# Second layer: counts as TensorE's weights, value parts side by side as moving data

**Profile.** The page is one execution under the profiler, slowest core; times in us unless marked ns, Lnnn a source line. Parts: engine busy times, 40 slices in busy tenths (PEclk is TensorE's granted clock), DMA queues, the critical chain, the costliest instruction groups (busy, mean ns, idle before and its releaser), DMA issues. The chain is left out here.

```text
span 4621.6 us, 103887 instructions
## 1 busy us (share of the span) xinstructions
PE 3497.9 (76%) x32143; PEld 2940.4 (64%) x32143; DVE 3319.0 (72%) x8239; ACT 1864.9 (40%) x4498; POOL 2905.8 (63%) x1711
## 2 busy tenths in 40 slices
PE   3555307988988888889991359989889889899955
PEld 2545306777777777777770347767767767777645
DVE  8999728878888888888881477766666666666427
ACT  1011005545555555555550424444444444444513
POOL 0000076888888888888883068877888777788300
PEclk8777658999999999999995659999999999999977
DMA  9990116777777777777778655555555545555761
GB/s 167 304 132 0 43 22 134 137 134 145 139 134 139 137 135 138 136 135 136 138 139 129 122 103 83 81 81 77 81 81 79 80 75 79 78 82 82 90 126 28
DMA packets 678459, 503.84 MB, mean 109 GB/s; under 512 B 305948, under 2 KB 591012, under 8 KB 676296
## 3 DMA queue, kind: packets, MB, share of 16 engines
q0 software_dynamic: 256832, 174.75, 34.5%
q1 hardware_dynamic: 421092, 322.34, 29.1%
HBM read 283.21 MB, written 240.09 MB: 113 GB/s over the span
## 5 line engine op out<-in xcount | busy, mean ns | idle before, releaser
L707 POOL DMA_INDIRECT gcn_sums<-fl_sums,fl_to_i x864 | 1470.1, 1702 | 307.4 <-DMA gcn_sums<-fl_sums,fl_to_i 151.7
L1535 POOL DMA_INDIRECT gcn_sums<-shared,ds_to_i x752 | 1303.3, 1733 | 533.4 <-ACT shared L1787 319.9
L1742 PE MATMUL bank<-ds_counts,ds_parts 128*128 128x256 bf16 x3675 | 605.9, 278 | 0.0
L1811 ACT COPY ds_turned<-bank 128x1024 bf16<-128x1024 bf16 (+1 forms) x325 | 313.1, 963 | 602.1 <-PE bank L1727 503.7
L931 ACT COPY fl_sums<-bank 128x256 f32<-128x256 f32 x864 | 324.0, 375 | 558.0 <-PE bank L859 416.0
L1775 ACT CAST ds_counts<-bank 128x392 bf16<-128x392 f32 x800 | 382.7, 490 | 225.7 <-PE bank L1686 204.5
L744 DVE SCALAR_TENSOR_TENSOR fl_same<-fl_key_b,fl_pat,from_me 128x128 f32<-128x128 bf16 x864 | 374.1, 445 | 132.0 <-PE bank L859 110.2
L1762 PE MATMUL bank<-ds_turned,ds_now 128*128 128x512 bf16 (+1 forms) x1950 | 463.4, 375 | 0.0
L372 PE MATMUL bank<-places,row_hot 128*128 128x200 bf16 x1616 | 268.4, 293 | 254.3 <-DVE places L325 254.3
L1671 DVE TENSOR_TENSOR src_sums<-src_sums,bank 128x512 f32<-128x512 f32 (+1 forms) x325 | 213.3, 656 | 259.3 <-PE bank L1762 254.5
L1704 PE MATMUL bank<-shared 128*128 128x128 f32 x1504 | 307.7, 309 | 116.7 <-DVE attr_sums L1588 88.1
(11 more groups left out here) (236 smaller groups left out, 7786.0 us busy)
## 6 DMA issues: line engine op xcount, KB each, us to landing
fl_attrs<-in_edge_attr SPq DMA_DIRECT2D x108, 512.0 KB
shared<-in_edge_attr SPq DMA_DIRECT2D x186, 256.0 KB
fl_rel_b<-dst_offset SPq DMA_DIRECT2D x108, 256.0 KB
fl_key_b<-src_key SPq DMA_DIRECT2D x108, 256.0 KB
gcn_sums<-zeros SPq DMA_DIRECT2D x40, 640.0 KB
shared<-src_key SPq DMA_DIRECT2D x94, 256.0 KB
gcn_sums<-fl_sums,fl_to_i POOLq DMA_INDIRECT x864
near<-src_float SPq DMA_DIRECT2D x1, 12892.0 KB
```

Source lines behind the costliest of these rows:

```text
L707: nc.gpsimd.indirect_dma_start(out=d.tab_gcn[j % K], out_offset=bass.IndirectOffsetOnAxis(ap=to_i[:, (GPI * kk + gi) % 4, j:j + 1], axis=0 ...
L1535: nc.gpsimd.indirect_dma_start(out=d.tab_gcn[j % K].rearrange("n (two f) -> (n two) f", two=2), out_offset=bass.IndirectOffsetOnAxis(ap=to ...
L1742: ins = nc.tensor.matmul(row_bank[:, 0:2 * P], parts[:, tile, s, :], counts[:, h, tile, :, :].rearrange("p b q -> p (b q)"), start=(tile = ...
```

**Timings so far.**

| what | value |
|---|---|
| time, median of three (lowest to highest) | 4618.35 us (4617.26 to 4620.77) |
| the profiled execution | 4623.39 us, span 4621.6 us |
| busy over the span: PE, DVE, ACT, POOL | 76%, 72%, 40%, 63% |
| row products (L1742) in the whole stage | first at 2768.4 us, last at 4427.2 us |
| 3800 to 4000 us, busy: PE, DVE, ACT, POOL | 181.34, 134.07, 90.66, 156.72 us |
| 3800 to 4000 us, granted TensorE clock | 0.97 of full speed |

**Task.**

```python
msg_fwd = jnp.concatenate([H[heads], E], axis=1) @ W_fwd + b_fwd
msg_back = jnp.concatenate([H[tails], E], axis=1) @ W_back + b_back
msg_dst = jnp.concatenate([tails, heads])
messages = jnp.concatenate([msg_fwd, msg_back], axis=0)
agg = jax.ops.segment_sum(messages, msg_dst, num_segments=n)
```

**Change tried.** The row product is turned round. Before, the parts of one value tile were the weights, three times per counts tile, and the counts of both destination tiles (256 columns) moved; the sum came out as features by nodes. Now the counts of one destination tile are the weights, two times per counts tile, and the three parts side by side (384 columns) move, so each of two banks gets nodes by three times 128 features. VectorE adds the three parts with two reductions ahead of the last block's add, and TensorE turns the two results (float32, 128 x 128) into `back_bank` in the next pair of tiles, after its second block turn. ScalarE copies them to `row_stage` from there, one pair of tiles later than before. The two banks are taken from the back products, which have one bank now in place of two.

```diff
--- before.py
+++ after.py
@@ -1378,6 +1378,7 @@
         numbers = sb("numbers", [P, P], BF16)
         ident_b = sb("ident_b", [P, P], BF16)
         row_stage = sb("row_stage", [F, 2, 2 * P])
+        row_sums = sb("row_sums", [P, 2, F])
 
         rec = sb("rec", [P, 2, REC, J])
         later = sb("later", [P, J])
@@ -1399,7 +1400,7 @@
         key_p = key_words.bitcast(BF16).rearrange("p (h q j) -> p h q j", h=2, j=J)
         pat_f = pat[:].bitcast(F32)
 
-        pair_bank, row_bank, back_bank = d.bank[0:2], d.bank[2], d.bank[3:5]
+        pair_bank, row_bank, back_bank = d.bank[0:2], d.bank[2:4], d.bank[4]
         turn_bank = d.bank[5][:].bitcast(BF16)
         sum_bank, win_bank = d.bank[6], d.bank[7]
         B = len(pair_bank)
@@ -1410,8 +1411,8 @@
         pair_ready, pair_copied = sem("pair_ready"), sem("pair_copied")
         turn_ready, turn_copied = sem("turn_ready"), sem("turn_copied")
         back_ready, src_added = sem("back_ready"), sem("src_added")
-        row_ready, row_copied = sem("row_ready"), sem("row_copied")
-        row_stored = [sem(f"row_stored{h}") for h in range(2)]
+        row_ready, row_summed, row_turned, row_copied = sem("row_ready"), sem("row_summed"), sem("row_turned"), sem("row_copied")
+        row_free = [sem(f"row_free{h}") for h in range(2)]
         now_ready, store_turns = sem("now_ready"), sem("store_turns")
         rec_in = [sem(f"rec_in{h}") for h in range(2)]
         key_in = [sem(f"key_in{h}") for h in range(2)]
@@ -1485,6 +1486,7 @@
                     else:
                         sp.dma_start(attrs[:, u, :, :], d.edge_attr[group_at(g), :].rearrange("(p j) f -> p j f", j=J)[:, u * U:(u + 1) * U, :]).then_inc(attr_in[u], 16)
 
+            sp.sem_inc(row_free[1], 16)
             load_group(0, 0, -PG)
             for c in range(CHUNKS):
                 tiles = slice(c * CHUNK, (c + 1) * CHUNK)
@@ -1496,7 +1498,7 @@
             def store(t, h):
                 sp.wait_ge(row_copied, t + 1)
                 sp.sem_inc(store_turns, 1)
-                sp.dma_start(d.row_t[:, bass.ds(t * 2 * P, 2 * P)], row_stage[:, h, :]).then_inc(row_stored[h], 16)
+                sp.dma_start(d.row_t[:, bass.ds(t * 2 * P, 2 * P)], row_stage[:, h, :]).then_inc(row_free[h], 16)
 
             def load(i, h, beside, last):
                 t = 2 * i + h
@@ -1518,7 +1520,7 @@
 
             loop(sp, load, load_table)
             for h in range(2):
-                sp.wait_ge(row_stored[h], 16 * ((SUPER + 1 - h) // 2))
+                sp.wait_ge(row_free[h], 16 * ((SUPER + 1) // 2))
 
         @block.gpsimd
         def _(pool):
@@ -1665,10 +1667,15 @@
                     u = BLOCKS * t + b
                     n = wide(b) * P
                     here = src_sums[:, b * HB * P:b * HB * P + n]
+                    if b == BLOCKS - 1:
+                        dve.wait_ge(row_ready, t + 1)
+                        for half in range(2):
+                            nc.vector.tensor_reduce(row_sums[:, half, :], row_bank[half][:, 0:3 * F].rearrange("p (s f) -> p f s", s=3),
+                                                    AX_X, ALU.add).then_inc(row_summed, 1)
                     dve.wait_ge(back_ready, u + 1)
                     if not first:
                         dve.wait_ge(src_added, u - BLOCKS + 1)
-                    nc.vector.tensor_tensor(here, here, back_bank[(BLOCKS * h + b) % 2][:, 0:n], ALU.add).then_inc(src_added, 1)
+                    nc.vector.tensor_tensor(here, here, back_bank[:, 0:n], ALU.add).then_inc(src_added, 1)
 
             loop(dve, add, lambda: add_window(NB - 1))
 
@@ -1711,6 +1718,14 @@
                 if c < BATCHES:
                     pairs(0, 0, c, first=True)
 
+            def turn_rows(t):
+
+                pe.wait_ge(row_summed, 2 * (t + 1))
+                pe.wait_ge(src_added, BLOCKS * (t + 1))
+                for half in range(2):
+                    ins = nc.tensor.transpose(back_bank[:, half * P:(half + 1) * P], row_sums[:, half, :], d.ident[:])
+                ins.then_inc(row_turned, 1)
+
             def products(i, h, beside, last):
                 t = 2 * i + h
                 first = isinstance(i, int) and t == 0
@@ -1730,18 +1745,18 @@
                 turn(0)
                 for b in range(BLOCKS):
                     turn(b + 1)
+                    if b == 0 and not first:
+                        turn_rows(t - 1)
                     ahead = [] if last else list(range(3 * b, min(3 * b + 3, BATCHES)))
                     steps = list(steps_of(b)) if beside else []
                     for k in range(wide(b)):
                         tile = b * HB + k
-                        if tile == 0 and not first:
-                            pe.wait_ge(row_copied, t)
                         if first and tile % CHUNK == 0:
                             pe.wait_ge(parts_ready[tile // CHUNK], 1)
-                        for s in range(3):
-                            ins = nc.tensor.matmul(row_bank[:, 0:2 * P], parts[:, tile, s, :],
-                                                   counts[:, h, tile, :, :].rearrange("p b q -> p (b q)"),
-                                                   start=(tile == 0 and s == 0), stop=(tile == HI - 1 and s == 2))
+                        for half in range(2):
+                            ins = nc.tensor.matmul(row_bank[half][:, 0:3 * F], counts[:, h, tile, half, :],
+                                                   parts[:, tile, :, :].rearrange("p s f -> p (s f)"),
+                                                   start=(tile == 0), stop=(tile == HI - 1))
                         if tile == HI - 1:
                             ins.then_inc(row_ready, 1)
                         if ahead:
@@ -1753,15 +1768,19 @@
                     u, v = BLOCKS * t + b, (BLOCKS * h + b) % 2
                     if b == 0:
                         pe.wait_ge(now_ready, t + 1)
+                    if b == 0 and not first:
+                        pe.wait_ge(row_copied, t)
                     pe.wait_ge(turn_copied, u + 1)
-                    if not (first and b < 2):
-                        pe.wait_ge(src_added, u - 1)
+                    if not (first and b == 0):
+                        pe.wait_ge(src_added, u)
                     n = wide(b) * P
                     for half in range(2):
                         for s in range(3):
-                            ins = nc.tensor.matmul(back_bank[v][:, 0:n], now[:, h, half, s, :], turned[:, v, half, 0:n],
+                            ins = nc.tensor.matmul(back_bank[:, 0:n], now[:, h, half, s, :], turned[:, v, half, 0:n],
                                                    start=(half == 0 and s == 0), stop=(half == 1 and s == 2))
                     ins.then_inc(back_ready, 1)
+                if last:
+                    turn_rows(t)
 
             loop(pe, products)
 
@@ -1810,9 +1829,17 @@
                     n = wide(b) * P
                     nc.scalar.copy(turned[:, v, :, 0:n], turn_bank.rearrange("p (b q) -> p b q", b=2)[:, :, 0:n]).then_inc(turn_copied, 1)
 
+                def keep_rows(t, h, i):
+
+                    act.wait_ge(row_turned, t + 1)
+                    at_least(act, row_free[h], 16 * i)
+                    nc.scalar.copy(row_stage[:, h, :], back_bank[:, 0:2 * P]).then_inc(row_copied, 1)
+
                 keep_turned(0)
                 for b in range(BLOCKS):
                     keep_turned(b + 1)
+                    if b == 0 and not first:
+                        keep_rows(t - 1, 1 - h, i)
                     ahead = [] if last else list(range(3 * b, min(3 * b + 3, BATCHES)))
                     steps = list(steps_of(b)) if beside else []
                     for n in range(max(len(ahead), len(steps))):
@@ -1826,10 +1853,8 @@
                                 act.wait_ge(parts_ready[c], 1)
                         at_least(act, back_ready, BLOCKS * t)
                         keep_now(t + 1, 1 - h)
-                act.wait_ge(row_ready, t + 1)
-                if not (isinstance(i, int) and i == 0):
-                    act.wait_ge(row_stored[h], 16 * i)
-                nc.scalar.copy(row_stage[:, h, :], row_bank[:, 0:2 * P]).then_inc(row_copied, 1)
+                if last:
+                    keep_rows(t, h, i)
 
             loop(act, copies)
```

**Estimate beforehand.** TensorE was taken to set the pace (busy 181 of 200 us, VectorE 134). Each boundary loses 0.9 us and gains 0.2, 0.7 net; 22 boundaries make 15 us, the single back bank nothing: 4632 us, range 4614 to 4648.

**After the run.** Slower: a run takes 0.53% more time than it did.

| kernel | median, us | lowest to highest | executions |
|---|---|---|---|
| before | 4617.26 | 4608.81 to 4620.77 | 5 |
| with the change | 4641.13 | 4632.64 to 4644.54 | 5 |

The change makes the kernel 23.9 us slower: the ratio is 1.0053, with a 95% interval from 1.0038 to 1.0068. The profiled execution of the changed kernel took 4639.96 us, its span is 4638.1 us.

What follows compares the result with a forecast made beforehand.

Steps and rivals of the forecast that it cites:

- the main term of the sum: Boundaries between pairs of tiles: 0.7 us net lost at each of 22 that carry edge steps, 15 us in all.
- The step that failed: Back products: the single back bank costs nothing, since VectorE adds a block long before the next one is multiplied.
- The boundary: Between two pairs of tiles: row products begin near 3671.8 in place of 3670.95, 0.9 us lost.
- The reductions: VectorE ahead of its last add at the boundary: two reductions of 384 elements, estimated at 0.52 us each.
- the add behind them: Boundary: VectorE's last add ends near 3671.3; TensorE, ready near 3670.7, waits 0.6 us.
- the two float32 turns: TensorE at the boundary: two float32 transposes, about 0.22 us each, 0.44 us together.
- the moved ScalarE copy: Boundary: without ScalarE's row copy, TensorE's second turn starts about 0.25 us earlier than 3670.49.
- the row products gain almost nothing: TensorE's row products: weight loads already hide behind the columns, so fewer loads save only 0.2 us a pair of tiles.
- The 5 ns a tile: Row products: saving from fewer loads on the same 768 columns, some 5 ns for each of 49 tiles.
- The other side that I had named: Row products: 49 fewer loads per pair save 20 ns each, VectorE has boundary slack; about 4605 us; faster by over 0.2%: 0.13.

**Why the prediction was right in its direction and wrong in its cause.**

I had forecast 4632 us in a range of 4614 to 4648, some 15 us slower. The kernel got 23.9 us slower. Direction and range held, but the main term of the sum was the wrong one. That the forecast came out near is luck: a cost that the sum put at nothing was about 21 us, and the 15 us that it did count were too many.

**The main cause is the single back bank.** To give the row products two banks, the change adds to the old row bank one of the two that the back products (the second products with the counts, which VectorE adds to `src_sums`) wrote in turn. TensorE may now multiply a block only when VectorE has added the block before. With two back banks put back and all else of the change kept, the kernel took 4619.7 us, 2.8 us over the kernel before (interval of the ratio 0.9997 to 1.0017, so no difference is shown); one back bank in the kernel before, alone, made it 16.4 us slower.

**The step that failed** said that the single back bank costs nothing, since VectorE adds a block long before the next one is multiplied. No row stood behind that; the prediction had of VectorE only that it is busy two thirds of the time (134 of 200 us), and the end of the add at one boundary. But VectorE's program has the first step of the next edge group ahead of that add, and this step waits for an edge record from a DMA. At one boundary of the kernel before VectorE stood 3.71 us for it:

```profile
3675.31 0.17 DVE L1595 TENSOR_TENSOR ds_to_f<-spare,ds_rec 128x8 f32<-128x8 f32 x1 [3.71 <-DMA ds_rec<-edge_records]
```

And at block 7 the back products of one pair started 0.20 us before the add of the block ahead had begun. The profile of the kernel before thus already held adds that only the second bank hid. In the traces, the waits for such adds stand behind 6.7 us from block 0 to 1, 5.1 us from block 6 to 7 (with two banks again it is 1.8 us below the kernel before) and 3.5 us at the end of the last three pairs, where VectorE makes 2.2 us of one-hot tiles ahead of an add: 6.8, 6.9 and 3.5 us between the change with one bank and with two, about 17 us. Those two traces lie 27.4 us apart, the medians 21 us. Most of the rest stands in the trace at the boundaries where the program loops turn (6.5 us); those vary by several microseconds from trace to trace, and I cannot tie them to the bank.

The Trainium skill, "PSUM — Partial Sum Buffer", section "Summary: rules for kernel authors", says to read PSUM from another bank than the one a running matmul writes, or at least from another quadrant, and to guard the banks by semaphores. The kernel's waits keep to that, and they would be needed here without it, since the bank holds sums that are not added yet. The runs show the price: 16.4 us where only the second bank was taken away.

**The boundary was over-sized.** For each of the 22 boundaries between two pairs of tiles with edge steps I had 0.9 us for the reductions and the turns, less 0.2 us for fewer row products, 0.7 us net. The trace shows 0.49 us at the boundary examined, in place of the 0.9. The reductions were sized well (1.02 us for two, 1.04 forecast). But TensorE waits for the add behind them 0.3 us or less in place of 0.6; the two float32 turns take 0.25 us in place of 0.44; and the moved ScalarE copy brings 0.07 us instead of 0.25: the turned copy now starts 0.17 us behind the end of its turn, and started only 0.21 us behind it before. With two back banks the boundaries at which no loop turns still last 6.6 us against 6.1, about 0.5 us each. Times 22 that is 11 us, and less the 4.3 us of the products some 7 us are left; the kernel measured 2.8 us over the kernel before, with an interval (-0.03% to +0.17%, -1 to +8 us) that takes in both that and nothing. Taking the reductions out, with the one bank kept, brought nothing (4643.35 us): in the trace the boundaries got 5.5 us shorter, the wait at block 1 took 3.7 us of it, and blocks 9 to 12 another 5.9 us, where TensorE's clock was at half in 19 of 22 rounds in place of 14.

**What I had not seen at all** is the store of the row sums. It stood in SyncE's queue ahead of the record load that VectorE needs before too, but the row copy that it waits for now comes later: at one boundary the store was issued 1.69 us behind the start of the last back products before and 4.36 us behind it now, and the record load 3.42 us and 5.65 us. First the kernel before (last back products at 3668.24), then the changed one (3674.96):

```profile
3669.93 0.79 SPq L1499 DMA_DIRECT2D row_sums_t<-ds_row_stage  x1
...
3671.66 0.33 SPq L1475 DMA_DIRECT2D ds_rec<-edge_records  x1
```

```profile
3679.32 0.36 SPq L1501 DMA_DIRECT2D row_sums_t<-ds_row_stage  x1
...
3680.61 0.33 SPq L1476 DMA_DIRECT2D ds_rec<-edge_records  x1
```

VectorE's wait for records grew from 111.9 to 171.3 us. With the store issued later it fell to 77.5 us and TensorE's wait at block 1 vanished, but the kernel stayed at 4642.6 us. With two back banks that wait of VectorE was 164.1 us and cost nothing that could be measured. So the store decides where TensorE waits when it has one bank. What its wait is worth in time is not shown, since TensorE's clock took the gain back: 19 of 22 stretches from block 9 to 10 were in part at half clock in place of 14, and the mean granted clock over the span was 0.890 to 0.893 in all six executions against 0.894 to 0.897 in the five of the changed kernel. Why the clock fell more often is open.

**What held**: the row products gain almost nothing, as the same columns pass. Alone they took 4.3 us off (ratio 0.9989, 0.9977 to 1.0001), where I had said 0.2 us a pair, 5 us in all. The 5 ns a tile behind that had no row; the starts show three products of 109 ns against two of 162 ns, 3 ns a tile, 4 us in all. The other side that I had named, loads worth 20 ns each, would have been over 20 us.

**What to carry to other kernels.**

Before a double buffer is given up, look in the profile for the latest moment at which its reader ever empties it, not at the reader's idle share: here an engine that is busy 67% of the time was late enough to hold up the next product in 20 of 22 rounds, behind a DMA that its program order puts first. Fewer instructions on the busiest engine brought next to nothing here, as the same columns pass; what was paid for is the bank that they needed. And when one of two late partners is made faster, as with the reductions here, a good part of the gain can go into the wait for the other. Where medians do not follow what the waits say, compare the granted clock before the waits are doubted.

**What the runs showed of the hardware that was not expected.**

TensorE's clock after two waits of nearly the same length differs. In the kernel before, the same six records took 0.94 us after a wait of 2.39 us and 1.31 us after one of 2.62 us, and the back products behind them 2.28 us in place of 1.46. The granted clock reads 1.00 of full speed from 3099.4 to 3105 us and 0.60 in the mean from 3166.0 to 3168.5 us, where it falls to half, the lower of its two levels (1.2 in place of 2.4 GHz). The stretch from block 9 to 10 accordingly is mostly either 7.5 us or 9.2 to 9.4 us long:

```profile
3099.42 0.94 PE L1704 MATMUL bank<-shared 128*128 128x128 f32 x6 [2.39 <-DVE attr_sums L1588]
...
3166.09 1.31 PE L1704 MATMUL bank<-shared 128*128 128x128 f32 x6 [2.62 <-DVE attr_sums L1588]
...
3168.25 2.28 PE L1762 MATMUL bank<-ds_turned,ds_now 128*128 128x512 bf16 x6
```

At the odd boundaries the loops turn, and TensorE stands with nothing to wait for in the profile, and then works at half its pace: eight turns take 1.04 us in place of 0.62, and the granted clock is 0.50 from 3181.6 to 3183 us. The boundary is 11.7 us long in place of 6.1. Rows of the kernel before:

```profile
3179.76 0.71 PE L1727 MATMUL bank<-ds_ident_b,ds_counts 128*128 128x128 bf16 x8 [2.79 <-issue]
...
3181.65 1.04 PE L1727 MATMUL bank<-ds_ident_b,ds_counts 128*128 128x128 bf16 x8 [1.18 <-ACT ds_turned L1811]
```

The length of the wait does not decide which it is. In the kernel before, 12 of the 22 waits ahead of block 10 are 2.35 to 2.39 us long; five of these came with the lower clock and seven without, and of the ten longer ones, 2.48 to 2.64 us, eight came with it and two without. Each time costs about 1.7 us. This is a large part of what the table's later columns show beside the edits, and five rounds more at the lower clock are about 8 us, nearly what TensorE had gained from block 0 to 1 and from 6 to 7 with the store issued later (6.8 and 2.5 us).
